# Batch 1's feed-forward input products as seven block products in place of eight

### What is the reference?

```python
def _swiglu(x, gate_w, hid_w, out_w):          # gate_w, hid_w: 1024 x 256; out_w: 256 x 1024
    return jax.nn.silu(x @ gate_w.T) * (x @ hid_w.T) @ out_w.T

def _L1_cond_ref(x, t, Wq, Wk, Wv, Wo, ...):
    x = x + _attention(_tc_rmsnorm(x, t, g1w, g1b, b1w, b1b), Wq, Wk, Wv, Wo)
    return x + _swiglu(_tc_rmsnorm(x, t, g2w, g2b, b2w, b2b), gate_w, hid_w, out_w)
```

### What was edited?

Batch 1's normed tokens, transposed, are a matrix of two blocks of rows (the 256 channels) by two blocks of columns (chunks 2 and 3); a pair of weight groups is a matrix of two by two blocks. The product of two such matrices is now made by Winograd's form of Strassen's scheme: seven block products of 128x512 in place of eight, four of them with sums of weight blocks and four with sums of token blocks. Each block product is one split product, three matmuls. The seven go into four PSUM banks; ScalarE copies the first, and VectorE adds the others up in five passes for each gate or hidden pair.

The weight sums (four of 128x512 for gate, four for hidden) are made by VectorE: gate's in step 117, two of hidden's in step 125, in the space of attention stacks that are no longer used, and the other two ahead of unit 8. Their high and low parts are made by ScalarE and VectorE among units 9 to 12, the token sums by VectorE among units 12 to 15. Batch 0 keeps its 16 units F. Batch 1's low parts of the hidden tiles move from GpSimd to VectorE. Both chunks' output tiles stay in PSUM, two to a bank, to the end, and both chunks are added to the residual and stored there. The buffers of the stacks are laid out anew.

```diff
+GROUPS = HT // 2
+SUMS = 4
+PRODUCTS = 7
+ADDS = 5
...
+        last_slot = (NG - 1) % SLOTS
+        slots = [slot for slot in range(SLOTS) if slot != last_slot]
+        q_st, k_st = ([None] * SLOTS for _ in range(2))
+        def stacks(which, name, scope):
+            for slot in slots:
+                which[slot] = sb(f"{name}{slot}", [P, PAIRS, SEQ], f32r, scope)
+            scope.close()
+        scope_q, scope_k, scope_s = ExitStack(), ExitStack(), ExitStack()
+        stacks(q_st, "q_st", scope_q)
+        sw_hi = [sb(f"sw_hi{w}", [P, SUMS, GROUPS, P], f32r) for w in range(2)]
+        stacks(k_st, "k_st", scope_k)
+        sw_f = [sb(f"sw_f{w}", [P, SUMS, GROUPS, P], f32, scope_s) for w in range(2)]
+        scope_s.close()
+        sw_lo = [sb(f"sw_lo{w}", [P, SUMS, GROUPS, P], f32r) for w in range(2)]
...
+        silu_g = [sb(f"silu_g{i}", [P, CW], f32) for i in range(4)]
+        h_pair = [sb(f"h_pair{i}", [P, CW], f32) for i in range(2)]
+        h_f = [buf[:, :] for buf in h_pair] + [xs2[:, 2 * i:2 * i + 2, :].rearrange("p t d -> p (t d)") for i in range(2)]
+        partial = [sb(f"partial{i}", [P, CW], f32) for i in range(2)]
+        third = sb("third", [P, CW], f32)
+        h_hi = [sb(f"h_hi{i}", [P, CW], f32r) for i in range(4)]
+        h_lo = [sb(f"h_lo{i}", [P, CW], f32r) for i in range(4)]
+        yn_hi += [sb("yn_hi2", [P, KT, CW], f32r), sb("yn_hi3", [P, 1, CW], f32r)]
+        yn_lo += [sb("yn_lo2", [P, KT, CW], f32r), sb("yn_lo3", [P, 1, CW], f32r)]
+        turn_3 = sb("turn_3", [P, 2, CW], f32r)
+        y_first = sb("y_first", [P, KT, CW], f32)
...
+        sum_steps = {WIDE + 3: [(0, k) for k in range(SUMS)], WIDE + 11: [(1, 0), (1, 1)]}
+        late_sums = [(1, 2), (1, 3)]
...
-        ffn_units = [(c, ht) for c in range(NCH) for ht in range(HT)]
+        ffn_units = [(c, ht) for c in range(BCH) for ht in range(HT)]
...
-               + [("F", n) for n in range(8, len(ffn_units) + OUT_LAG)])
+               + [("F", 8)] + [step for i in range(SUMS) for step in [
+                   ("sum", i // 2, 2 * (i % 2)), ("sum", i // 2, 2 * (i % 2) + 1), ("F", 9 + i)]]
+               + [("turn", 0), ("F", 13), ("turn", 1), ("F", 14), ("turn", 2), ("turn", 3), ("F", 15)]
+               + [("G", 0), ("F", 16), ("H", 0), ("F", 17)]
+               + [step for g in range(1, GROUPS) for step in [
+                   ("G", g), ("O", g - 1, 0, 2), ("H", g), ("O", g - 1, 2, 4)]] + [("O", GROUPS - 1, 0, 4)])
...
+        A_BANK, B_BANK, C_BANK, D_BANK = ring_banks
+        BLOCKS = ((0, 0), (1, 1), (1, 0), (0, 1))
+        BLOCK_BUF = (1, 2, 0, 3)
...
+            def copy_first(g, w):
+                i = 2 * g + w
+                act.wait_ge(product_filled, PRODUCTS * i + 1)
+                if i >= 2:
+                    act.wait_ge(added, ADDS * (i - 1))
+                nc.scalar.activation(partial[w][:, :], psum[:, A_BANK, :], ACT.Copy).then_inc(first_copied, 1)
+            def gate_silu(g, k):
+                i = 2 * g
+                if BLOCKS[k] == (0, 0):
+                    act.wait_ge(product_filled, PRODUCTS * i + 5)
+                    if g:
+                        act.wait_ge(h_made, block_no(g - 1, k))
+                    src = psum[:, A_BANK, :]
+                else:
+                    act.wait_ge(added, ADDS * i + (0, 3, 4, 5)[k])
+                    src = silu_g[k][:, :]
+                nc.scalar.activation(silu_g[k][:, :], src, ACT.Silu).then_inc(silu_done, 1)
+            def high_block(g, k):
+                act.wait_ge(h_made, block_no(g, k))
+                if g:
+                    act.wait_ge(block_used, block_no(g - 1, k))
+                elif k < 2:
+                    act.wait_ge(h_used, BCH * (HT - 1))
+                else:
+                    wait_filled(act, "out", BCH - 1, CT - 1)
+                nc.scalar.activation(h_hi[BLOCK_BUF[k]][:, :], h_f[k], ACT.Copy).then_inc(block_hi_ready, 1)
...
+                elif what == "sum":
+                    w, k = rest
+                    act.wait_ge(sum_made, SUMS * w + k + 1)
+                    nc.scalar.activation(sw_hi[w][:, k, :, :], sum_space(w, k), ACT.Copy).then_inc(sum_hi_ready, 1)
+                elif what == "G":
+                    g = rest[0]
+                    copy_first(g, 0)
+                    gate_silu(g, 0)
+                    gate_silu(g, 1)
+                    if g:
+                        high_block(g - 1, 2)
+                        high_block(g - 1, 3)
+                    gate_silu(g, 2)
+                    gate_silu(g, 3)
+                elif what == "H":
+                    g = rest[0]
+                    copy_first(g, 1)
+                    for k in range(2 if g < GROUPS - 1 else len(BLOCKS)):
+                        high_block(g, k)
...
 
+            def whole(dst, w, i, kt):
+                hi, lo = (part[:, w, kt, :].rearrange("p (g i c) -> p g i c", g=GROUPS, i=2)[:, :, i, :].bitcast(f32)
+                          for part in (fw_hi, fw_lo))
+                return nc.vector.tensor_tensor(dst, hi, lo, ALU.add)
+            def sum_weights(w, k):
+                s0, s1, s2, s3 = (sum_space(w, i) for i in range(SUMS))
+                if k == 0:
+                    whole(s2, w, 1, 0)
+                    link(whole(s0, w, 1, 1))
+                    last = nc.vector.tensor_tensor(s0, s2, s0, ALU.add)
+                elif k == 1:
+                    dve.wait_ge(sum_made, SUMS * w + 1)
+                    link(whole(s3, w, 0, 0))
+                    last = nc.vector.tensor_tensor(s1, s0, s3, ALU.subtract)
+                elif k == 2:
+                    last = nc.vector.tensor_tensor(s2, s3, s2, ALU.subtract)
+                else:
+                    dve.wait_ge(sum_made, SUMS * w + 3)
+                    link(whole(s3, w, 0, 1))
+                    last = nc.vector.tensor_tensor(s3, s3, s1, ALU.subtract)
+                last.then_inc(sum_made, 1)
+            def low_sum(w, k):
+                dve.wait_ge(sum_hi_ready, SUMS * w + k + 1)
+                nc.vector.tensor_tensor(sw_lo[w][:, k, :, :], sum_space(w, k), sw_hi[w][:, k, :, :].bitcast(f32),
+                                        ALU.subtract).then_inc(sum_lo_ready, 1)
...
+                if k == 0:
+                    for c in range(BCH, NCH):
+                        for kt in range(KT):
+                            wait_evacuated(dve, "y_T", c, kt)
+                    dve.wait_ge(yn_lo_ready, len(norm_no))
+                    wait_filled(dve, "WO", NCH - 1, 1)
+                    ins = nc.vector.tensor_tensor(b11, b12, b11, ALU.subtract)
+                elif k == 1:
+                    nc.vector.tensor_tensor(b12, b22, b12, ALU.subtract).then_inc(turn_made, 1)
+                    ins = nc.vector.tensor_tensor(b22, b22, b11, ALU.subtract)
+                elif k == 2:
+                    ins = None
+                else:
+                    ins = nc.vector.tensor_tensor(b21, b21, b22, ALU.subtract)
+                if ins is not None:
+                    ins.then_inc(turn_made, 1)
+                hi, lo = token_sum(k)
+                dve.wait_ge(turn_made, (1, 3, 3, 4)[k])
+                nc.vector.tensor_copy(hi, turn_space(k)).then_inc(turn_hi_ready, 1)
+                dve.wait_ge(turn_hi_ready, k + 1)
+                nc.vector.tensor_tensor(lo, turn_space(k), hi.bitcast(f32), ALU.subtract).then_inc(turn_lo_ready, 1)
+            def second(i):
+                dve.wait_ge(first_copied, i + 1)
+                dve.wait_ge(product_filled, PRODUCTS * i + 2)
+                nc.vector.tensor_tensor(partial[i % 2][:, :], psum[:, B_BANK, :], partial[i % 2][:, :], ALU.add
+                                        ).then_inc(added, 1)
+                dve.wait_ge(product_filled, PRODUCTS * i + 3)
+                dve.wait_ge(added, ADDS * i + 1)
+                nc.vector.tensor_tensor(third[:, :], psum[:, C_BANK, :], partial[i % 2][:, :], ALU.add).then_inc(added, 1)
+            def add_22(i, dst):
+                dve.wait_ge(product_filled, PRODUCTS * i + 4)
+                dve.wait_ge(added, ADDS * i + 2)
+                nc.vector.tensor_tensor(dst, psum[:, D_BANK, :], third[:, :], ALU.add).then_inc(added, 1)
+            def add_21(i, dst):
+                dve.wait_ge(product_filled, PRODUCTS * i + 6)
+                nc.vector.tensor_tensor(dst, psum[:, C_BANK, :], partial[i % 2][:, :], ALU.add).then_inc(added, 1)
+            def add_12(i, dst):
+                dve.wait_ge(product_filled, PRODUCTS * i + 7)
+                nc.vector.tensor_tensor(dst, psum[:, D_BANK, :], partial[i % 2][:, :], ALU.add).then_inc(added, 1)
+            def hidden(g, k, src):
+                dve.wait_ge(silu_done, block_no(g, k))
+                nc.vector.tensor_tensor(h_f[k], src, silu_g[k][:, :], ALU.mult).then_inc(h_made, 1)
+            def low_block(g, k):
+                dve.wait_ge(block_hi_ready, block_no(g, k))
```

(210 more changed lines are left out.)

23 lines of the change are left out of this document (12 added, 11 removed).

### What did one profiled run look like?

The page is one execution under the profiler, slowest core; times in us unless marked ns, Lnnn a source line. Parts: engine busy times, 40 slices in busy tenths (PEclk is TensorE's granted clock), DMA queues, the critical chain, the costliest instruction groups (busy, mean ns, idle before and its releaser), DMA issues.

```text
span 537.4 us, 10421 instructions
## 1 busy us (share of the span) xinstructions
PE 525.8 (98%) x4176; PEld 294.3 (55%) x4176; DVE 386.3 (72%) x430; ACT 367.8 (68%) x698; POOL 158.1 (29%) x163
## 2 busy tenths in 40 slices
PE   8899999999999999999999999999999999999997
PEld 7685653333333333344343333332268988888887
DVE  5737899999999999997979999995525431121212
ACT  3557458998998998987979988999964432232222
POOL 5128522122032220033310010102745742223322
PEclk9999999999999999999999999999999999999999
DMA  5478995012623513302400700000000010010101
GB/s 213 164 227 298 242 291 171 13 56 74 117 59 87 111 51 76 70 23 59 84 14 15 140 13 22 17 14 23 22 14 9 1 40 1 2 40 0 41 0 40
DMA packets 23446, 39.67 MB, mean 74 GB/s; under 512 B 7437, under 2 KB 10125, under 8 KB 23397
## 3 DMA queue, kind: packets, MB, share of 16 engines
q1 hardware_dynamic: 21140, 32.18, 21.9%
q10 hardware_dynamic: 2256, 6.82, 4.7%
HBM read 21.58 MB, written 15.07 MB: 68 GB/s over the span
## 4 chain that ended last, share of the span: by engine, by line
PE 89%; DVE 5%; ACT 3%; DMA 1%; issue 1%; ACTq 0%; POOL 0%; DVEq 0%
PE psum L1222 31%; PE psum L1240 29%; PE psum L1343 25%; DVE nmax L1056 2%; PE psum L1370 1%; ACT prob L918 1%; PE psum L1199 1%; DVE xs L1048 1%; PE psum L1323 1%; DMA scr_qk<-qk_parts 1%; DMA qc<-in_coef 1%; PE psum L1307 1%; PE psum L1279 1%; ACT qk_parts L835 0%; ACTq L529 0%
## 5 line engine op out<-in xcount | busy, mean ns | idle before, releaser
L1056 DVE TENSOR_REDUCE nmax<-psum 128x1 f32<-128x1024 f32 x256 | 309.2, 1221 | 21.7 <-PE psum L1240 21.7
L925 ACT ACTIVATE prob<-psum 128x512 f32<-128x512 f32 x456 | 246.2, 597 | 29.7 <-PE psum L1307 7.4
L1240 PE MATMUL psum<-k_st,q_st 48*128 48x512 f32 x512 | 176.9, 445 | 1.1 <-DVE nmax L1056 0.8
L1307 PE MATMUL psum<-q_st,k_st 50*128 50x512 f32 x456 | 166.5, 445 | 0.4 <-DMA q_st<-scr_max 0.4
L1343 PE MATMUL psum<-prob,v_sb 128*17 128x256 f32 (+1 forms) x1928 | 157.3, 398 | 1.2 <-ACT prob L918 0.4
L1240 PEld LDWEIGHTS psum<-k_st,q_st 48*128 48x128 f32 x512 | 73.3, 184 | 101.6 <-DVE nmax L1056 83.9
L1183 DVE TENSOR_TENSOR h_f<-psum,silu_g 128x512 f32<-128x512 f32 x32 | 22.1, 690 | 84.1 <-PE psum L1222 75.6
L1343 PEld LDWEIGHTS psum<-prob,v_sb 128*17 128x17 f32 x1928 | 32.0, 95 | 82.1 <-ACT prob L925 67.9
L973 ACT ACTIVATE silu_g<-psum 128x512 f32<-128x512 f32 x32 | 19.1, 596 | 75.0 <-PE psum L1222 75.0
L1307 PEld LDWEIGHTS psum<-q_st,k_st 50*128 50x128 f32 x456 | 69.1, 184 | 2.2 <-issue 0.8
L791 POOL TENSOR_TENSOR h_lo<-h_f,h_hi 128x512 fp32r<-128x512 f32 x32 | 41.3, 1292 | 76.4 <-ACT h_hi L948 76.4
(11 more groups left out here) (112 smaller groups left out, 559.8 us busy)
## 6 DMA issues: line engine op xcount, KB each, us to landing
scr_qk<-qk_parts SPq DMA_DIRECT2D x16, 512.0 KB, 3.9
k_st<-scr_qk SPq DMA_DIRECT2D x12, 384.0 KB, 6.4
q_st<-scr_qk SPq DMA_DIRECT2D x12, 384.0 KB, 8.9
scr_qk<-qk_parts SPq DMA_DIRECT2D x16, 256.0 KB, 5.1
f_raw<-in_ft ACTq DMA_DIRECT2D x6, 512.0 KB, 3.8
attn<-ot SPq DMA_DIRECT2D x64, 32.0 KB, 2.0
x_t<-in_xt SPq DMA_DIRECT2D x3, 512.0 KB, 3.2
out_x<-attn SPq DMA_DIRECT2D x3, 512.0 KB, 2.9
```

Source lines behind the costliest of these rows:

```text
L925: nc.scalar.activation(prob_of(s, *HEAD_ORDER[h]), e_bank("S", s, h), ACT.Exp).then_inc(e_used, 1)
L1056: nc.vector.tensor_reduce(out=nmax[:, b, e, pair, t:t + 1], in_=max_slot(item), axis=AX.XY, op=ALU.max, negate=True).then_inc(max_used, 1)
L1240: return nc.tensor.matmul(max_slot(item)[:, half, :], q_st[g % SLOTS][rows, pair, lt * P:(lt + 1) * P], k_st[g % SLOTS][rows, pair, half * ...
L1307: nc.tensor.matmul(e_bank("S", s, i), k_st[g % SLOTS][rows, pair, kt * P:(kt + 1) * P], q_st[g % SLOTS][rows, pair, half * HALF:(half + 1) ...
```

### How fast was the old version?

| | before |
|---|---|
| time, median of 3 runs | 539.62 us (539.36 to 540.14) |
| profiled execution, its own time | 539.16 us |
| its span | 537.4 us |
| TensorE busy (PE) | 525.8 us, 98% of the span, 4176 matmuls |
| VectorE busy (DVE) | 386.3 us, 72% |
| ScalarE busy (ACT) | 367.8 us, 68% |
| GpSimd busy (POOL) | 158.1 us, 29% |
| TensorE on the chain that ended last | 89% of the span, 31% in line 1222, the split products |
| VectorE busy from 440 to 537 us | 19.5 us of 97 |
| ScalarE busy from 440 to 537 us | 25.2 us of 97 |

### What did the forecast say?

TensorE was taken to bound the kernel from 400 us to the end, busy and never waiting long. Sum: 539.6 - 5.5 + 0.3 + 0.4 + 0.5 = 535.3 us, with a range of 533.8 to 538.2 us.

### Faster or slower?

Change in run time: -0.73%.

| | before | after |
|---|---|---|
| median of all executions timed side by side | 542.41 us (22) | 538.15 us (22) |
| lowest and highest of them | 538.62, 549.64 us | 534.61, 545.15 us |
| ratio after to before, the most disturbed executions left out | | 0.9927, 95% interval 0.9899 to 0.9955 |
| profiled execution, its own time (its span) | 539.16 us (537.4 us) | 545.15 us (543.4 us) |
| TensorE busy in it | 525.8 us, 4176 matmuls | 530.6 us, 4152 matmuls |

The kernel is 0.7% faster. The scatter goes with TensorE's granted clock: the executions after with a mean clock of 0.977 or 0.978 took 544.5 to 545.2 us, those with 0.998 or more 534.6 to 535.3 us. An execution with a mean granted clock of 0.998 or more is called undisturbed here, and such executions are also compared alone.

A forecast was written before the change was run, and what follows sets the result against it.

The forecast's parts named there:

- the base of the sum: Time of the kernel before, taken as 539.6 us, from which the forecast's terms were subtracted and added.
- The 24 matmuls: Batch 1's input products on TensorE: 8 split products fewer, 24 matmuls of 512 columns at 0.229 us, 5.5 us saved.
- Small waits in the dense stretch: TensorE's rounds of 7.7 us: VectorE's nine passes, 6.2 us, fit in each; 0.3 us allowed for small waits.
- The weight sums in the attention loop: Gate's eight passes, about 5.5 us, fill VectorE's 5.63 us idle before batch 0's first y_T; 0.4 us allowed.
- The end: After the last matmuls: last adds wait for banks of two tiles, chunk 2's 512 KB store overlaps them; 0.5 us added.
- The rival that did not hold: VectorE falls 0.8 us behind in each of eight rounds and sets their length: 6.4 us, giving 541.7 us; slower 0.08.

### Why was the prediction wrong, and which of its terms held?

**The main cause of the gain.** The change makes 56 block products of batch 1's feed-forward inputs in place of 64, which takes 24 matmuls of 512 columns off TensorE, the engine that is busy without a gap there. With one product of each round made a second time, and so the 24 matmuls put back, the kernel took 540.43 us against 534.82 us with the change and 538.96 us before it (medians of executions whose mean granted clock was 0.998 or more). That is the whole gain and 1.5 us more, and the 1.5 us are the longer end that the change brings.

**The step that failed: the base of the sum.** The forecast was an absolute time, 535.3 us with a range of 533.8 to 538.2 us, and its sum started from 539.6 us, the median of three executions of the kernel before that lay within 0.8 us. Timed side by side, 22 executions of each kernel had medians of 542.41 us before and 538.15 us after, the upper edge of the range; the measured ratio of 0.9927 on 542.41 us gives 538.5 us, above it. The step took 539.6 us for the kernel's time and priced stretches at a lower TensorE clock at nothing, without giving a reason. They raise the median of all executions over that of the undisturbed ones by 542.41 - 538.96 = 3.5 us before and by 538.15 - 534.82 = 3.3 us after. From 542.4 us the same terms would have given 538.1 us. The profile before, with a clock of 1.00, showed no such stretch, and the three first times gave no hint of one; the three that the traces show later last 17 to 24 us each, and what starts one stays open.

**The 24 matmuls, 5.5 us forecast: right.** They were priced at 24 x 0.229 us, from the distance of starts and not from the 0.40 us that the entries show as busy. The stretch from the loop's last y_T pass to the end of the last matmul became 148.11 - 142.47 = 5.64 us shorter. Putting the matmuls back cost 5.43 us of that stretch and 5.6 us of the time. Had the busy time been used, it would have been 24 x 0.40 = 9.6 us. The Trainium skill (TensorE: Matmul & The Clock Gate, section "Wait — 56ns, not 53.3ns?") states 215.7 ns from start to start for 512 columns at full clock. By that figure the term is an estimate of 5.2 us; this case's traces show 0.229 to 0.230 us with a weight load before each matmul, so the measurement decides.

**Small waits in the dense stretch, 0.3 us forecast.** There were none that count: the 21 matmuls of a round start within 4.83 us, 0.230 us each, and from 470 us to the end the trace shows one wait of a weight load, of 0.2 us.

**The weight sums in the attention loop, 0.4 us forecast.** They cost nothing. The eight passes filled the 5.63 us in which VectorE had idled, and ended 0.20 us before the transposes that it had to take next. The scaling behind them took 4.81 us beside GpSimd, but it had taken 4.80 us before, and the idle time of 0.81 us behind it stayed.

**The end, 0.5 us forecast: the term that was mis-sized.** It cost 1.57 us. The prediction said that the last adds would wait for banks of two tiles and that chunk 2's store of 512 KB would overlap them, and put 0.5 us on both together, with no row behind the figure. In truth both chunks' outputs, 1 MB, now leave after 538.47 us, 0.55 us ahead of the end of the last matmul; before, half of it was issued at 507.14 us, 27 us ahead of that end. The stores of 128 KB landed 3.0 to 3.1 us after their issue in place of 1.8 us. With chunk 2's store left out they landed after 1.8 us again and the end was 3.14 us in place of 4.38 us; with chunk 2's blocks computed first it was 3.16 us and the kernel 0.6 us faster. So the store costs 1.24 us. While the stores run, the trace shows 322 to 360 GB/s, at which 512 KB are an estimate of 1.5 to 1.6 us. The other 0.33 us over the old end of 2.81 us go with the adds that wait for whole banks: the last of them ends 0.81 us behind the last matmul, where it was 0.46 us before, and the last stores are issued 0.35 us later. No run isolates this share. The Trainium skill (DMA: Bandwidth & Descriptors, section "Anatomy of one DMA — SWDGE (gpsimd) path") gives a fixed cost of about 2.0 us for a DMA, fitted for transfers issued by GpSimd. The 1.8 us of a store of 128 KB, issued by the other engines, are below it, although they hold the movement of the bytes too.

**The sum.** The forecast change was 4.3 us, and undisturbed executions show 4.1 us. This closeness is in part luck: 0.3 and 0.4 us were not lost and 0.1 us more was won, while 1.1 us more was lost at the end.

**The rival that did not hold.** The way to a slower kernel was that VectorE falls behind in every round. Its budget of about 6.2 us of passes in a round of 7.7 us was near: they took 5.88 us, and it idled 1.80 us of 7.68 us in the later rounds. Around the one round in which it also adds chunk 1 only 0.22 us was left, which the prediction did not foresee. With two more passes in seven of the eight rounds the kernel lost 2.2 us, not the 10 us that it would have if VectorE set the pace throughout, and 2.0 us of that were lost around that one round.

### What carries over to other kernels?

Where TensorE runs without gaps, price a matmul by the distance between starts, not by its busy time, and ask whether the other engines have room for the sums that a scheme with fewer products needs: here 64 us more of VectorE's busy time, low parts taken over from GpSimd among it, bought 5.6 us. Look for the round with the least room and not for the typical one. Look at when each output leaves: a reordering that completes all outputs at the end turns a hidden store into one that stands behind the last instruction, and ordering the last blocks so that one part of the output is whole early gives part of it back. Put added work where a trace shows an idle stretch of known length, and check that length against the passes one by one. Before an absolute time is forecast, time the kernel before often enough to see its scatter, and read the granted clock beside each time: three executions missed 2.8 us here, two thirds of the effect.

### What did the runs show of the hardware that was not expected?

- TensorE's granted clock fell to 0.50 from about 79 us on in three of the six profiled executions, for 24 us in the one after, for 17 us in that of the kernel with chunk 2's blocks first, and for 24 us in that with two more passes. What TensorE did ahead of it does not tell them apart: in the 5 us from 75 us on it was busy 3.95 us in the profile before, where the clock stayed, and 3.95, 3.90 and 3.46 us in the three where it fell. On the experiments' chip 19 of 35 executions of the kernel before had a mean clock under 0.998; of the changed kernel, on the first chip, and its four variants it was 34 of 64, so the change is not seen to alter how often it happens. The stretch of 24 us in the profile after cost 10 us. Why it comes in one execution and not in the next stays open.
- Hidden's two sums in the loop, passes that read and write SBUF beside a GpSimd at work, took 1.65 us each; the same pass among gate's sums, with GpSimd idle, took 0.69 us. In the timeline of VectorE of the kernel after:

```profile
381.22 0.69 DVE L1271 TENSOR_TENSOR sw_f<-sw_f 128x512 f32<-128x512 f32 x1
...
399.00 1.65 DVE L1271 TENSOR_TENSOR sw_f<-sw_f 128x512 f32<-128x512 f32 x1
```

- Passes of VectorE that don't depend on each other start 0.60 us apart though each is shown busy for 0.69 us; where one waits for the other's result the distance is 0.80 us (504.00 to 504.80 against 507.40 to 508.00). Nine passes took 508.60 + 1.28 - 504.00 = 5.88 us, less than the 6.2 us of 9 x 0.69 us.
